# Side products moved from behind the fourth score product to behind the weighted sum, in a fused adaLN transformer block

**Profile.** How to read it: one execution, slowest core, us unless ns; L and a number is a source line. 1 busy time by engine, 2 the same in 40 slices (tenths; PEclk the granted TensorE clock), 3 DMA queues, 4 the chain that set the end, 5 groups by cost and what they waited for, 6 DMA issues and landing times.

```text
span 922.0 us, 13955 instructions
## 1 busy us (share of the span) xinstructions
PE 835.7 (91%) x4954; PEld 336.7 (37%) x4954; DVE 739.5 (80%) x985; ACT 665.2 (72%) x1321; POOL 410.2 (44%) x424
## 2 busy tenths in 40 slices
PE   5599899999999999999999999999999999999743
PEld 3243233333333433343333433343333433343333
DVE  6497998898898789888998789878989798872154
ACT  6017778878877787878887788778877787878520
POOL 2001152235665348343754457253833465337644
PEclk9559999999999999999999999999999999999875
DMA  3900300041113000310113000310110000000000
GB/s 119 277 13 2 115 25 20 18 127 47 36 48 105 24 25 25 115 40 21 48 47 104 13 24 25 127 36 25 46 28 11 12 25 25 1 2 24 1 12 12
DMA packets 33229, 42.54 MB, mean 46 GB/s; under 512 B 3908, under 2 KB 18696, under 8 KB 33160
## 3 DMA queue, kind: packets, MB, share of 16 engines
q1 hardware_dynamic: 33160, 41.65, 15.5%
HBM read 22.24 MB, written 18.87 MB: 45 GB/s over the span
## 4 chain that ended last, share of the span: by engine, by line
PE 73%; DVE 16%; ACT 6%; issue 2%; POOL 1%; DMA 1%; SPq 0%; POOLq 0%; ACTq 0%
PE ring L494 28%; PE o_ps L401 24%; PE ring L401 11%; DVE nm L1132 10%; PE ring L398 6%; ACT prob L804 5%; PE mx L457 4%; ACT osb L657 1%; DMA kparts<-prob 1%; DVE gc L1237 1%; DVE hsc L1229 1%; DMA kop<-kparts 0%; DVE hmax L1224 0%; DVE qop L1075 0%; DVE hinv L1232 0%
## 5 line engine op out<-in xcount | busy, mean ns | idle before, releaser
L1132 DVE TENSOR_REDUCE nm<-mx 128x1 f32<-128x1024 f32 x512 | 613.4, 1215 | 113.7 <-PE mx L457 108.5
L804 ACT ACTIVATE prob<-ring 128x512 f32<-128x512 f32 x1024 | 546.6, 603 | 117.9 <-PE ring L494 113.4
L457 PE MATMUL mx<-kop,qop 62*128 62x512 f32 x1024 | 396.7, 466 | 17.9 <-DMA kop<-kparts 8.8
L494 PE MATMUL ring<-qop,kop 64*128 64x512 f32 x1024 | 385.2, 451 | 16.6 <-ACT prob L804 14.4
L401 PE MATMUL o_ps<-prob,vst 128*9 128x512 f32 x2048 | 268.6, 596 | 12.0 <-ACT osb L657 10.1
L494 PEld LDWEIGHTS ring<-qop,kop 64*128 64x128 f32 x1024 | 168.2, 185 | 289.9 <-ACT prob L804 243.5
L457 PEld LDWEIGHTS mx<-kop,qop 62*128 62x128 f32 x1024 | 170.6, 191 | 52.7 <-DVE nm L1132 36.3
L401 PEld LDWEIGHTS o_ps<-prob,vst 128*9 128x9 f32 x2048 | 31.3, 88 | 87.8 <-ACT prob L804 51.5
L946 POOL TENSOR_TENSOR attn<-nsb,rden 128x128 f32<-128x128 f32 x32 | 13.0, 407 | 110.7 <-DVE rden L1147 110.7
L959 POOL TENSOR_SCALAR tg<-gc 128x352 f32<-128x352 f32 x28 | 38.8, 1387 | 20.6 <-DVE gc L1237 20.6
L953 POOL TENSOR_TENSOR th<-hh,hinv 128x352 f32<-128x352 f32 x30 | 22.9, 786 | 41.0 <-DVE hinv L1232 41.0
(11 more groups left out here) (165 smaller groups left out, 727.1 us busy)
## 6 DMA issues: line engine op xcount, KB each, us to landing
qop<-qparts SPq DMA_DIRECT2D x64, 128.0 KB, 3.7
kop<-kparts SPq DMA_DIRECT2D x32, 256.0 KB, 3.9
kparts<-parts SPq DMA_DIRECT2D x14, 512.0 KB, 3.8
qparts<-parts SPq DMA_DIRECT2D x14, 512.0 KB, 4.8
xin<-in_L_attn_x SPq DMA_DIRECT2D x8, 256.0 KB, 3.6
qop<-shift SPq DMA_DIRECT2D x128, 4.0 KB
xres<-in_L_attn_x SPq DMA_DIRECT2D x8, 256.0 KB, 2.9
out<-res SPq DMA_DIRECT2D x7, 256.0 KB, 2.6
```

The source lines that it names most:

```text
L457: last = nc.tensor.matmul(mxbank(("mx", u))[:, half * 512:(half + 1) * 512], qop[rows, 2 * g + v, q * P:(q + 1) * P].bitcast(F32R), kop[ro ...
L494: nc.tensor.matmul(free(("st", i, kt, idx))[:, :], kop[at:at + SROWS, 2 * g + r // 2, kt * P:(kt + 1) * P].bitcast(F32R), qop[at:at + SROW ...
L804: nc.scalar.activation(prob[:, kt % 2, ORDER[idx], :], ps[:, :], ACT.Exp, scale=SCALE).then_inc(s_emp, 1)
L1132: v.tensor_reduce(nm[:, j % 2, col:col + 1], mxbank(("mx", u))[:, :], AX_X, ALU.max, negate=True).then_inc(s_mxe, 1)
```

**Timings so far.**

| what | before |
|---|---|
| median of three runs | 923.27 us |
| the profiled execution: its own time, and the span of its profile | 923.75 us, 922.0 us |
| TensorE busy | 835.7 us (91%) |
| VectorE busy | 739.5 us (80%) |
| ScalarE busy | 665.2 us (72%) |
| GpSimd busy | 410.2 us (44%) |
| exponentials, x1024 | 546.6 us, 603 ns each |
| reductions of `mx`, x512 | 613.4 us, 1215 ns each |
| chain that ended last | TensorE 73%, VectorE 16%, ScalarE 6% |
| a query projection (512 columns) behind the weighted sum, TensorE | 1.12 us |
| a gate product (352 columns) behind the fourth score, TensorE | 0.86 us |

**Task.**

```python
mod = (silu(c) @ wmod).reshape(4, 6, 1, 128)
sa, ca, ga, sb, cb, gb = (mod[:, k] for k in range(6))
ga = sign(ga) * max(abs(ga), 0.25);  gb = sign(gb) * max(abs(gb), 0.25)
h = layernorm(x) * (1 + ca) + sa
q, k, v = split_heads(h @ Wq.T), split_heads(h @ Wk.T + bk), split_heads(h @ Wv.T)
attn = softmax(q @ k.T / sqrt(8))
x = x + ga * (merge(attn @ v) @ Wo.T + bo)
h = layernorm(x) * (1 + cb) + sb
# fp4_linear quantizes both operands in blocks of 16 to FP4 and back, then multiplies
g = silu(fp4_linear(h, w_gate)) * fp4_linear(h, w_up)
x = x + gb * fp4_linear(g, w_down)
```

**Change tried.** The 121 side products with `at` 1 are issued behind the weighted sum, after `idx` 1, and behind the product with `at` 0 where the step has one. The same is done to the numbering of the ring and to the order of ScalarE, which reads them between the second and the third exponential of the step. Which step a product belongs to, and the order on VectorE, on GpSimd and in the DMA queue, are as before.

```diff
@@ the ring's numbering
-                    if idx % 2 == 1 and misc(i, kt, idx // 2):
-                        RN[misc(i, kt, idx // 2)] = len(RN)
+                    for at in range(2):
+                        if idx == 1 and misc(i, kt, at):
+                            RN[misc(i, kt, at)] = len(RN)
@@ TensorE, and the same on ScalarE
-                        if idx % 2 == 1 and misc(i, kt, idx // 2):
-                            others(misc(i, kt, idx // 2))
+                        for at in range(2):
+                            if idx == 1 and misc(i, kt, at):
+                                others(misc(i, kt, at))
```

**Outcome.** The edit cost 6.5% of the run time.

The changed kernel takes 983.32 us (median of four runs, 977.19 to 989.43) against 923.36 us (922.27 to 923.62): a ratio of 1.0652, 95% interval 1.0565 to 1.0738, slower by 60 us. Two of the four runs lie near 978 us with a mean granted clock of 0.956 and 0.959, two near 989 us with 0.942 and 0.940; only a run of the first kind has a trace, and all that follows is about its 978.24 us (span 976.5 us).

The account below looks back on a forecast made before the run. Steps were taken as bound by TensorE's issue before, and by product and ScalarE's read ahead of the third exponential after. Gates 20.4, ups 7.8 and others 20 to 27 us gave 48 to 55 us more: 973 us, between 959 and 985.

Parts of the forecast that it names:

- a step with a fourth-place product is bound by TensorE's issue: Main loop before the change: 3.35 us between weighted sums with a key projection, 3.09 us with a gate product.
- the difference of 0.41 us: Projection steps: the same kind of product costs 3.76 - 3.35 = 0.41 us more behind the weighted sum.
- Gates: Steps with a gate product, read twice by ScalarE: 3.82 instead of 3.09 us, 28 x 0.73 = 20.4 us.
- Ups: Steps with an up product, read once in 0.46 us: about 3.36 us, 28 x 0.28 = 7.8 us more.
- The others: The 65 other moved products: 0.3 to 0.41 us more each, 20 to 27 us together.
- VectorE's reductions may absorb a few microseconds: Where VectorE's reductions set the pace, a few microseconds of the added time may vanish; VectorE has 16% of the chain.
- The time: Whole changed kernel: 973 us, between 959 and 985 us; slower by over 0.2% was given 97%.
- That VectorE sets the pace, and the order does not matter: Most of these steps: TensorE and ScalarE have slack, time stays near 923 us; within 0.2% was given 2%.
- That a full-height product beside the weighted sum is the whole cost: Rival for products ahead of the weighted sum: TensorE's order alone costs, reads do not matter, 977 to 978 us; no chance given.

**Why the prediction was right, and where a term was off.**

**The cause.** No weighted sum may start before the fourth exponential of the step before has ended. In the fourth place, behind the fourth score product, a side product ran on TensorE while ScalarE still had exponentials to do, and its read came behind the one that is waited for: in a gate step of the kernel before, that exponential had ended 0.50 us before the weighted sum started. Directly behind the weighted sum, the product and ScalarE's read of it stand in a line between the weighted sum and the third exponential, with ScalarE idle for 0.95 us (gate) or 1.21 us (projection) until the product is there. A projection step went from 3.35 to 3.76 us, a gate step from 3.09 to 3.72 us, and the 121 steps with a moved product make 51.0 of the 53.1 us that the loop became longer. No engine got more work.

**What of it is product, what is read.** With the products put ahead of the weighted sum, so that ScalarE reads them while the sum runs, the kernel took 957.2 us instead of 977.4: 20 us were ScalarE's, about 13 us of reads and 7 us of its copy of the weighted sums. The other 35 us over the kernel before are product time that is no longer hidden: a gate product keeps TensorE for 0.79 us and made a step of 2.65 us one of 3.09 in the fourth place and one of 3.44 ahead of the weighted sum. With only the gates' tanh moved behind the fourth exponential it took 969.5 us, 7.9 us less for the same work.

A read of 0.46 us lets ScalarE's next instruction start after 0.34 to 0.36 us, and an exponential takes 603 ns; so a gate's two reads hold the line up for 0.70 us and not 0.92. Moving one of them won about 0.29 us and not 0.34: behind a single such read the third exponential starts 0.53 us after the start of its own score, for which it has to wait anyway. The Trainium skill, page "ScalarE: Activation LUTs", section "What ACT_TABLE_LOAD costs", gives an activation with immediate operands as 186 ns and 0.833 ns for each element of a row, and an overlap of about 93 ns of two in a row. By that rule 512 columns would take an estimated 613 ns; the trace agrees within 2%, with 603 ns for an exponential, and a second one in a row starts 0.49 us after the first.

**The steps of the prediction.**

- That a step with a fourth-place product is bound by TensorE's issue, and one with it behind the weighted sum by a line through both engines: right. In the kernel before, TensorE went through a gate step from product to product without waiting for ScalarE. Its first chunk already had a step of the other kind (3.76 us with a query projection behind the weighted sum), and the moved query projections took the same 3.77 us. The step of 3.35 us that the prediction calls a key projection held a query projection too, so the difference of 0.41 us compares like with like; a key projection grew by 0.50 us.
- Gates, 28 times 0.73 us = 20.4 us: measured 19.5 us, by errors that cancel. An ordinary gate step grew by 0.64 us, not 0.73, since adjacent reads overlap by 0.1 us, where the prediction added their full 0.92 us (in the same way the 0.60 us that it gave a projection's read is 0.49 to 0.50 us up to the start of the third exponential). The seven at the first key tile of a pair grew by 1.08 us: there ScalarE's copy of the weighted sums, which had been partly hidden beside TensorE, fell into the line as well. This was not in the sum. The seven behind the turn (transposition) of the weighted sums grew by 0.44 us only, from a step that took 3.67 us already. With that copy moved into ScalarE's idle time the step went from 4.31 to 3.73 us and the kernel from 977.4 to 971.5 us.
- Ups, 28 times 0.28 = 7.8 us: measured 8.5 us. The predicted 3.36 us less 3.09 is 0.27 and not 0.28, which changes little. Of the ups, 21 took 3.44 us, 0.36 more than before, because the third exponential waits for its own score there and not for the read; the seven in a step that already held another side product grew by 0.15 us only. The others, 20 to 27 us: measured 23.0 us, with turns at 0.22 us, below the stated span of 0.3 to 0.41, and the five turns at first key tiles at 0.83 us, above it for the same reason as the gates.
- That VectorE's reductions may absorb a few microseconds: this failed. Steps without a moved product grew by 2.1 us instead, and VectorE was idle for 54 us more, waiting for TensorE. Nothing was absorbed, and in six steps, 2.99 instead of 2.65 us long, time was added: in each of them TensorE waited 0.41 us for a reduction.
- The time: 973 us was forecast; the traced execution took 978.2 us and the median of the first four runs was 983.3 us. The steps with a moved product made 51.0 us, and the middle of the sum was 51.5: here misses of both signs cancelled, the copy (too little) against the overlap of reads (too much). The forecast took about 2 us off that middle for the absorption. The 5 us between 973 and the traced execution are these 2 us, 2.1 us in steps without a moved product and 1.4 us behind the loop, which were not in the sum; the 0.5 us by which the moved steps came out below the middle and the 0.5 us by which the traced execution of the kernel before lay above its median cancel. The other 5 us are runs near 989 us at a lower mean clock (0.94 against 0.956), which the sum did not have and whose cause is open; when the same kernel was measured again its median was 977.4 us.

**The rivals.** That VectorE sets the pace, and the order does not matter, is refuted by its idle time. That a full-height product beside the weighted sum is the whole cost, whatever ScalarE reads, is refuted by the kernel with the products just ahead of the sum, at 957.2 us, and by the tanh that was moved on ScalarE alone. With the products behind the third score the kernel took 975.9 us, when 957 had been expected from the same line, because a term of it was mis-sized: one pair of score and maximum product ahead of the side product costs 0.43 us, where 0.33 had been taken, and one exponential less behind the read gives 0.49 us, so only 0.06 us a step were won. Whether the weighted sum is held by the fourth exponential itself or by the last score's wait for a PSUM bank, which end at the same moment, was not separated. A product that waited for nothing started 0.43 us after a single pair, and the weighted sum starts 0.49 us after its pair; by this estimate the exponential is the later of the two by 0.06 us, but no run shows it. In the changed kernel's gate step the weighted sum starts 0.49 us after the last score ahead of it and never passes it, so either wait holds up all that follows. The Trainium skill, page "TensorE: Matmul & The Clock Gate", section "The mechanism" of its Part 3, has matmuls start and end in program order; the trace agrees.

**What to carry to other kernels.**

In a loop where two engines hand work to each other, find the one instruction that the next round waits for, and put side work, and above all the other engine's read of it, behind that instruction in program order and not ahead of it. The product itself belongs where its engine would otherwise wait. Where an order has to have a read ahead of that instruction, put the product one long instruction earlier, so that the read falls under it: here this took 957.2 us instead of 977.4. This kernel held the experiment already: its first chunk had products in the new place, and the distance between two weighted sums gave the price before anything was changed.

**What the runs showed that had not been expected.**

- A full-height product behind a single pair of half-height products starts 0.43 us after that pair; behind two pairs (the fourth place, kernel before) it starts 0.66 us after the first, 0.33 us for each. The single pair takes 0.10 us more, and over 121 steps that was 12 of an expected gain of 20 us.
- The changed kernel's times fall into two levels, 977.2 to 978.2 us and 985.6 to 989.4 us, with mean granted clocks of 0.956 to 0.959 and 0.940 to 0.945; the kernel with the products behind the third score shows the same (975.3 to 976.4 us at 0.955, 985.69 us at 0.943). The kernel before (921.98 to 924.98 us), and the three variants held against the changed kernel, showed no second level in their runs. In the traced runs, all of the lower level, the clock is 1.00 (2.4 GHz) from 75 us to the end of the loop; it is 0.50 (1.2 GHz) from 60 to 67 us, where the loop begins, 0.75 to 0.92 on average in the 8 us behind that, and below 1.00 again only behind the loop. What brings the second level was not found.
